# Linear attention block on eight cores: separate roots, identity products, later loads, a last stage by tile

## The chip, the cores and the metric

The kernel runs on the eight cores of one Trainium2 chip, four cores on each of two dies. Each core has TensorE (PE; its weight loads are PEld), VectorE (DVE), ScalarE (ACT), GpSimd (POOL) and SyncE (SP), which here only issues DMAs; each engine works through its own queue in order. The metric is the time of one execution on the device in microseconds, and it is that of the slowest core.

## The reference

For each of two batches of 2048 tokens of width 512 (16 heads of 32):

```python
xn = layer_norm(x, norm_g, norm_b)
q = softmax((xn @ Wq + bq) per head, axis=-1)      # over the 32 columns of a head
k = softmax((xn @ Wk + bk) per head, axis=tokens)  # over all 2048 tokens
v = (xn @ Wv + bv) per head
ctx = einsum('bnhd,bnhl->bhdl', k, v)
y = einsum('bnhd,bhdl->bnhl', q, ctx)
scale, shift = split(silu(cond) @ emb_W + emb_b)
h = layer_norm(y, sn_g, sn_b) * (1 + scale) + shift
out = x + cond * (silu(h) @ out_W + out_b)
```

## The kernel before

Four cores share a batch. Each core reads all 2048 tokens of it (16 tiles of 128, loaded as 8 pairs), because the softmax of the keys runs over all tokens, and writes its own 512 tokens (tiles 0 to 3, `NT = 4`). Products that need accuracy are split into float16 halves: `z` (the normalised x) and each weight have a high and a low part, and three products replace one.

*Making z.* For each pair, VectorE computes mean and variance (`stats_x`, `aggregate_x`), GpSimd the root (`root_x`, lines 367 to 380; pairs 2 and 3 in one call of four columns), ScalarE z in float32 (`normalise_tile`), VectorE its high part (`high_z`, line 607), GpSimd the low part (`low_z_first`, line 314, by tile up to tile 7; `low_z`, line 321, by pair behind). Tiles 0 to 3 are turned by TensorE (`turn_z`) and kept by ScalarE (`keep_zT`); the others by DMA transposes that SP issues (line 255), each behind its low part. SP's queue also holds the loads: x pairs 1 to 5, Wq, the front half of emb_W and x pair 6 ahead of the transposes, x pair 7 ahead of tile 7's, Wv behind tile 11's.

*Keys.* `first_group_k` makes the keys of tiles 0 to 3; the loop `h = 1` to `3` (lines 1057 to 1065) makes those of four tiles each, in four blocks `j` of 12 products (`product_k`). Groups of products that need little stand in this loop at fixed places: `spread_size(1)` after (1, 1) spreads the largest entry of Wq over all partitions and waits for a diagonal that VectorE writes on line 699; `spread_bias(0)` after (2, 3) spreads `t_bias`, the bias of the queries, which VectorE sums on lines 647 to 653. `bias_k` computes the bias of the keys, one input chunk a call. ScalarE's keys (`keep_k`), column maxima on VectorE (`column_max`) and the preparation of Wq stand in those engines' queues at the places (h, j) that the code lists.

*Queries and context.* `product_q` makes the queries of four tiles. Then TensorE accumulates G = z' exp(k) over 16 tiles (`product_g`, line 1012), while ScalarE and VectorE make the exponentials and SP transposes them. `product_ctx` multiplies G by Wv; ahead of its first part, four products of `s_diag` (sums of the softmax on a diagonal) with the row `vb_row` add the bias of the values (line 1106). `scale_ctx` divides by the sums and masks the heads.

*Last stage.* `product_y` makes y of four tiles; VectorE takes statistics, GpSimd's `root_y` the roots of two tiles at a time, ScalarE normalises tiles 0 to 2 and VectorE tile 3, TensorE turns two tiles (`turn_pair`), ScalarE applies silu on pieces of 256 columns, VectorE splits them (`high_s`, `low_s`), and TensorE makes the output products (`out_high` line 1147, `out_low` line 1154, line 1198 for tile 3). `finish` adds the residual, and SP stores.

## Time and profile before

| | us |
|---|---|
| three runs: lowest, median, highest | 158.34, 159.04, 159.14 |
| the profiled execution | 158.41 |
| its span on the slowest core (core 1) | 156.4 |
| spans of the other cores | 154.2 to 155.1 |
| busy on the slowest core: PE, DVE, ACT, POOL | 137.8, 115.5, 68.9, 62.4 |

The rows further down have times in us from the span's start; "x24" is a count of instructions, and brackets hold the idle time ahead of the first and what ended it. PEclk is the granted clock of TensorE as a share of 2.4 GHz: 1.00 or 0.50 (1.2 GHz), and a mean where it changed inside a window.

### The profile page before, as it was taken

The numbers are of one execution on the slowest core, as the hardware profiler recorded it, in microseconds if no ns is written. First come the engines' busy times: TensorE is split into PE (matmuls) and PEld (weight loads), VectorE is DVE, ScalarE is ACT, GpSimd is POOL, SyncE is SP. The second block draws the span as 40 slices with busy tenths as digits, with TensorE's granted clock in tenths as the row PEclk, the third lists the DMA queues.
The fourth block names the chain that finished last, engine by engine and source line by source line (L and its number), as shares of the span: only waits on it lengthen the run. The fifth ranks groups of instructions, "written<-read, shape, count | busy, mean of one in ns | idle before, by whom it ended". The sixth has DMA issues, their size and how long they took to land.

```text
span 156.4 us, 2098 instructions; the slowest of 8 cores (154.2 to 156.4 us)
## 1 busy us (share of the span) xinstructions
PE 137.8 (88%) x737; PEld 79.4 (51%) x737; DVE 115.5 (74%) x223; ACT 68.9 (44%) x118; POOL 62.4 (40%) x71
## 2 busy tenths in 40 slices
PE   0488999809999997999999999999999999949992
PEld 0477688703354443444444444484454588924461
DVE  0599989599986499658798999999945633636752
ACT  3056339290565621377957961048009110263400
POOL 4354778676155000000077993994960000240000
PEclk9999999995799999999999999999999999996999
DMA  3999977989870988836654606610670000000033
GB/s 109 275 298 319 260 304 203 193 198 177 115 250 20 192 129 237 245 117 115 119 99 86 123 0 118 127 27 2 132 137 0 0 4 0 0 0 0 0 138 134
DMA packets 34638, 19.56 MB, mean 125 GB/s; under 512 B 29987, under 2 KB 30275, under 8 KB 34628
## 3 DMA queue, kind: packets, MB, share of 16 engines
q1 hardware_dynamic: 34576, 19.40, 52.1%
q8 instruction: 6, 0.10, 0.3%
q10 hardware_dynamic: 52, 0.02, 0.1%
q14 instruction: 4, 0.03, 0.1%
HBM read 11.03 MB, written 1.05 MB: 77 GB/s over the span
## 4 chain that ended last, share of the span: by engine, by line
PE 65%; DVE 12%; POOL 6%; DMA 6%; issue 4%; ACT 4%; SPq 1%; POOLq 0%; DVEq 0%; ACTq 0%
PE ps L1012 27%; PE ps L969 15%; PE ps L944 7%; PE ps L1147 4%; DMA zT<-z 3%; DVE bn L598 3%; DMA x_own<-in_x 3%; PE ps L1109 2%; POOL root L376 2%; POOL z L314 2%; DVE wq L738 2%; PE ps L1198 2%; PE ps L1154 2%; ACT wq L460 2%; DVE t_bias L650 1%
## 5 line engine op out<-in xcount | busy, mean ns | idle before, releaser
L969 PE MATMUL ps<-zT,wk 128*128 128x512 f16 (+1 forms) x240 | 47.8, 365 | 5.6 <-DMA zT<-z 4.8
L1012 PE MATMUL ps<-zT,z 128*128 128x512 f16 x192 | 42.4, 379 | 0.0
L969 PEld LDWEIGHTS ps<-zT,wk 128*128 128x128 f16 x240 | 25.2, 106 | 27.4 <-issue 10.3
L1012 PEld LDWEIGHTS ps<-zT,z 128*128 128x128 f16 x192 | 18.8, 98 | 21.5
L470 ACT ACTIVATE kT<-ps,inv_k 128x512 f32<-128x512 f32 x16 | 10.8, 683 | 21.2 <-PE ps L969 21.2
L333 POOL TENSOR_TENSOR x_ring<-x_ring,q_max 128x512 f32<-128x512 f32 x4 | 5.3, 1331 | 31.1 <-DVE q_max L687 31.1
L621 DVE TENSOR_REDUCE k_max<-kT 128x1 f32<-128x512 f32 x16 | 10.9, 679 | 7.8 <-ACT kT L470 7.7
L640 DVE TENSOR_TENSOR raw_c<-z_sb,raw_c 128x512 f16<-128x512 f32 x16 | 15.6, 996 | 1.0 <-ACT raw_c L492 0.9
L434 ACT ACTIVATE z_sb<-x_ring,nmr,root 128x512 f32<-128x512 f32 x12 | 9.1, 805 | 7.6 <-POOL nmr L380 7.6
L492 ACT ACTIVATE raw_c<-z_sb 128x512 f16<-128x512 f32 x16 | 10.1, 630 | 4.2 <-DMA zT<-raw_c 3.7
L607 DVE TENSOR_SCALAR z<-x_ring,root,nmr 128x512 f16<-128x512 f32 x12 | 10.1, 890 | 2.4 <-POOL nmr L380 2.4
L321 POOL TENSOR_TENSOR z<-z_sb,z 128x1024 f16<-128x1024 f32 x4 | 8.8, 2204 | 7.0 <-DVE z L607 5.4
L487 ACT ACTIVATE z_sb<-kT,m_neg 128x512 f32<-128x512 f32 x16 | 11.4, 710 | 0.2 <-DVE m_neg L634 0.2
L314 POOL TENSOR_TENSOR z<-z_sb,z 128x512 f16<-128x512 f32 x8 | 9.3, 1184 | 4.1 <-ACT z_sb L434 4.1
L944 PE MATMUL ps<-wq,zT 128*128 128x512 f16 x48 | 10.7, 379 | 0.0
L413 POOL TENSOR_SCALAR y_half_v<-y_mv 128x2 f32<-128x2 f32 x2 | 0.5, 234 | 20.6 <-DVE y_mv L888 20.6
L364 POOL TENSOR_SCALAR wv<-wv,cols 128x512 f32<-128x512 f32 x4 | 7.7, 1945 | 2.2 <-DVE t_bias L653 2.2
L1147 PE MATMUL ps<-wo,raw_a 128*128 128x512 f16 x24 | 7.2, 458 | 1.1 <-DVE raw_a L900 1.1
L500 ACT ACTIVATE x_ring<-ps 128x512 f32<-128x512 f32 x4 | 2.3, 596 | 12.6 <-PE ps L1022 12.6
L598 DVE BATCH_NORM_STATS2 bn<-x_ring 128x6 f32<-128x512 f32 x12 | 7.6, 678 | 0.0
L944 PEld LDWEIGHTS ps<-wq,zT 128*128 128x128 f16 x48 | 4.6, 98 | 6.0 <-DVE x_ring L682 0.5
L962 PE MATMUL ps<-cols,raw_a 128*128 128x1 f32 x32 | 6.4, 324 | 1.3 <-DMA raw_a<-in_Wk 1.3
(125 smaller groups left out, 200.5 us busy)
## 6 DMA issues: line engine op xcount, KB each, us to landing
x_ring<-in_x SPq DMA_DIRECT2D x6, 512.0 KB, 9.6
raw_a<-in_Wk SPq DMA_DIRECT2D x4, 256.0 KB, 5.8
raw_b<-in_Wq SPq DMA_DIRECT2D x1, 1024.0 KB, 15.9
raw_c<-in_emb_W SPq DMA_DIRECT2D x1, 1024.0 KB, 19.4
wv<-in_Wv SPq DMA_DIRECT2D x1, 1024.0 KB, 7.4
raw_a<-in_emb_W SPq DMA_DIRECT2D x1, 1024.0 KB, 8.6
raw_b<-in_out_W SPq DMA_DIRECT2D x1, 1024.0 KB, 8.4
out_own<-z_sb SPq DMA_DIRECT2D x3, 256.0 KB, 2.4
```

Of the source, the lines that this page charges most:

```text
L314: pool.tensor_tensor(zl[:, t, :], z_sb[:, t // 2 % 2, t % 2, :], zh[:, t, :], ALU.subtract).then_inc(S["zl_first"], 1)
L470: act.activation(kT[:, j, h * W:(h + 1) * W], ps[:, K_BANK + j, :], ACT.Identity, scale=inv_k[:, 0:1]).then_inc(S["k_ready"], 1)
L487: act.activation(ek[:, n % ES, :], kT[:, j, h * W:(h + 1) * W], ACT.Exp, bias=m_neg[:, j:j + 1], accum_out=s_part[:, j, h:h + 1]).then_inc ...
L492: act.activation(eT[:, n % ES, 0, :], ek[:, n % ES, :], ACT.Copy).then_inc(S["eh_ready"], 1)
L598: dve.bn_stats(bn6[:, t % TG, :], x_of(g)[:, u, :]).then_inc(S["x_stats"], 1)
L607: dve.tensor_scalar(zh[:, t, :], x_of(g)[:, t % 2, :], root[:, t:t + 1], nmr[:, t:t + 1], ALU.mult, ALU.add).then_inc(S["zh_ready"], 1)
L621: dve.tensor_reduce(k_max[:, j, h:h + 1], kT[:, j, h * W:(h + 1) * W], AX.X, ALU.max).then_inc(S["kmax_done"], 1)
L640: dve.tensor_tensor(eT[:, n % ES, 1, :], ek[:, n % ES, :], eT[:, n % ES, 0, :], ALU.subtract).then_inc(S["el_ready"], 1)
L944: last = pe.matmul(ps[:, bank, :], part(j), w[:, s, j, :], start=(n == 0), stop=(n == 3 * C - 1))
L969: last = pe.matmul(ps[:, K_BANK + j, first:end], wk[:, s, i, j * P:(j + 1) * P], zT[:, zT_slot(h), sz, i, first:end], start=(begins and i ...
L1012: last = pe.matmul(ps[:, G_BANK + c, :], z[:, t, c * P:(c + 1) * P], e[:, s, t % TG, :], start=(t == 0 and n == 0), stop=(t == 2 * NP - 1 ...
L1147: pe.matmul(ps[:, y_bank(t), :], silu_of(0, t, j), wo[:, s, j, :], start=(j == 0 and s == 0), stop=False)
```

## The change

- `root_x(2, 4)` on GpSimd becomes `root_x(2, 3)` and `root_x(3, 4)`; `ROOTS` counts them.
- On TensorE, 24 products of the identity with itself (128 columns, float16) stand ahead of `first_group_k`, where `bias_k(2)` stood; that moves behind `turn_z(3)`.
- Three loads are issued later: the front of emb_W behind tile 11's transpose, x pair 7 behind tile 7's instead of ahead of it, Wv behind the last transpose of z.
- `spread_bias(0)` moves from (2, 3) to (3, 1), and ScalarE's `keep_bias(0)` from (3, 0) to (3, 2).
- The bias of the values leaves TensorE: VectorE prepares `mask_r` (head mask over sums) and `vb_mask` (head mask times bias), and multiplies and adds on two blocks at a time.
- The last stage goes by `LAST_STEPS`: tile 0, tile 1, then tiles 2 and 3. Roots, transposes, silu and the splitting follow these steps (pieces of 128, 128 and 256 columns), TensorE finishes tile 0, then tile 1, then tile 2, and `normalise_last` moves behind the fifth `high_s`.

The diff, without the renamed semaphores and index arithmetic that follow from it:

```diff
-        s_diag = sb("s_diag", [P, C, P])
+        mask_r = sb("mask_r", [P, C, P])
...
-        ROOTS = (1, 2, 3, 3, 4, 4, 5, 5)
+        ROOTS = (1, 2, 3, 4, 5, 5, 6, 6)
...
+        LAST_STEPS = ((0, 1), (1, 2), (2, 4))
...
-            sp.dma_start(emb_parts[0], chunked(emb_W)[:, 0:C // 2, :]).then_inc(S["emb_front_in"], 16)
             load_x(6)
 
             for t in range(TG, 2 * NP):
-                if t == FIRST - 1:
+                if t == FIRST:
                     load_x(7)
...
                 if t == 3 * TG - 1:
-                    sp.dma_start(wv[:, :, :], chunked(Wv)).then_inc(S["wv_in"], 16)
-
+                    sp.dma_start(emb_parts[0], chunked(emb_W)[:, 0:C // 2, :]).then_inc(S["emb_front_in"], 16)
+
+            sp.dma_start(wv[:, :, :], chunked(Wv)).then_inc(S["wv_in"], 16)
...
-            root_x(2, 4)
+            root_x(2, 3)
+            root_x(3, 4)
             for t in range(4, FIRST):
                 low_z_first(t)
...
-            for h in range(NO):
-                root_y(h)
+            for n in range(3):
+                root_y(n)
...
-                    elif (h, j) == (3, 0):
+                    elif (h, j) == (3, 2):
                         keep_bias(0, qb_row[:, :], 1.0)
...
-            keep_bias(1, vb_row[:, :], Z_SCALE)
+            keep_bias(1, vb_row[:, :], 1.0)
...
             normalise_y(0)
             normalise_y(1)
-            silu(0)
-            silu(1)
+            for j in range(C):
+                silu(0, j)
+            for j in range(2):
+                silu(1, j)
             normalise_y(2)
-            for n in range(2, NO * C):
-                silu(n)
+            for j in range(2, C):
+                silu(1, j)
+            for j in range(C):
+                silu(2, j)
...
-            for j in range(C):
-                dve.tensor_scalar(s_diag[:, j, :], ident[:, :], s_col[:, j:j + 1], None, ALU.mult).then_inc(
-                    S["s_diag_ready"], 1)
...
+            for j in range(C):
+                dve.tensor_scalar(mask_r[:, j, :], head_mask[:, :], r_s[:, j:j + 1], None, ALU.mult).then_inc(
+                    S["mask_r_ready"], 1)
+            dve.wait_ge(S["bias_ready"], 2)
+            dve.tensor_tensor(vb_mask[:, :, :], vb_row[:, :].rearrange("p (j c) -> p j c", j=C),
+                              head_mask[:, :].rearrange("p (o c) -> p o c", o=1).broadcast_to([P, C, P]),
+                              ALU.mult).then_inc(S["vb_masked"], 1)
...
-            def scale_ctx(j):
-                dve.wait_ge(S["ctx_done"], j // 2 + 1)
-                dve.scalar_tensor_tensor(out=ctx_bd[:, j, :], in0=ctx_block(j), scalar=r_s[:, j:j + 1],
-                                         in1=head_mask[:, :], op0=ALU.mult, op1=ALU.mult).then_inc(S["ctx_ready"], 1)
...
+            def scale_ctx(n):
+
+                dve.wait_ge(S["ctx_done"], n + 1)
+                dve.tensor_tensor(ctx_bd[:, 2 * n:2 * n + 2, :], ctx_pair(n), mask_r[:, 2 * n:2 * n + 2, :],
+                                  ALU.mult).then_inc(S["ctx_step"], 1)
+
+            def add_value_bias(n):
+                dve.wait_ge(S["ctx_step"], n + 1)
+                dve.tensor_tensor(ctx_bd[:, 2 * n:2 * n + 2, :], ctx_bd[:, 2 * n:2 * n + 2, :],
+                                  vb_mask[:, 2 * n:2 * n + 2, :], ALU.add).then_inc(S["ctx_ready"], 1)
...
             stats_y(0)
+            aggregate_y(0)
             stats_y(1)
-            aggregate_y(0)
             aggregate_y(1)
...
             high_s(0)
-            normalise_last()
-            for n in range(1, NO * C):
+            for n in range(1, 3 * C):
                 high_s(n)
                 low_s(n - 1)
-            low_s(NO * C - 1)
+                if n == C:
+                    normalise_last()
+            low_s(3 * C - 1)
...
                 turn_z(2)
                 turn_z(3)
+                pe.wait_ge(wk_in[2], 16)
+                pe.wait_ge(wk_in[3], 16)
+                bias_k(2)
                 bias_k(3).then_inc(S["kb_done"], 1)
...
+            def warming_products(count):
+
+                for n in range(count):
+                    pe.matmul(ps[:, K_BANK, 0:P], ident16[:, :], ident16[:, :], start=True, stop=True)
...
             turn_z(1)
-            pe.wait_ge(wk_in[2], 16)
-            pe.wait_ge(wk_in[3], 16)
-            bias_k(2)
+            warming_products(24)
             first_group_k()
...
                     if (h, j) == (1, 1):
                         spread_size(1)
-                    elif (h, j) == (2, 3):
+                    elif (h, j) == (3, 1):
                         spread_bias(0)
...
-                    for j in range(C):
-                        pe.matmul(ctx_block(j), s_diag[:, j, :], vb_row[:, j * P:(j + 1) * P], start=(j % 2 == 0),
-                                  stop=False)
...
-            turn_pair(0)
+            turn_step(0)
             pe.wait_ge(S["wo_lo"], 1)
-            for j in range(C):
-                pe.wait_ge(S["sh_ready"], j + 1)
-                for t in range(2):
+            for t in range(NT - 1):
+                for j in range(C):
+                    pe.wait_ge(S["sh_ready"], C * last_step(t) + j + 1)
                     out_high(t, j)
-                if j == 1:
-                    turn_pair(1)
-            for t in range(2):
-                out_low(t)
-            for t in range(2, NT - 1):
-                for j in range(C):
-                    pe.wait_ge(S["sh_ready"], C * (t // 2) + j + 1)
-                    out_high(t, j)
+                    if (t, j) == (0, 0):
+                        turn_step(1)
+                    elif (t, j) == (1, 1):
+                        turn_step(2)
                 out_low(t)
```

## Rows read from the trace of the kernel before

**Rows 1.** Spans of all cores and their mean granted clock.

```profile
core 1: 156.4 us, clock 0.967
...
core 4: 155.1 us, clock 0.989
```

**Rows 2.** Chain of waits, core 1: start, us, what.

```profile
82.48 20.72 PE ps L1012 x96
...
125.21 0.89 PE ps L1106 x8
```

**Rows 3.** TensorE's timeline, core 1: start, us, instructions, idle before and releaser.

```profile
35.57 8.22 PE L969 MATMUL ps<-zT,wk 128*128 128x512 f16 x24 [4.79 <-DMA zT<-z]
43.63 0.38 PE L1027 MATMUL ps<-diag,ones 128*128 128x128 f32 x2
43.85 15.70 PE L969 MATMUL ps<-zT,wk 128*128 128x512 f16 x72
60.42 1.12 PE L1038 MATMUL ps<-t_bias,ones 128*128 128x512 f32 x2 [0.87 <-DVE t_bias L653]
```

**Rows 4.** TensorE's timeline of core 0, then one row of core 5.

```profile
42.24 0.49 PE L1027 MATMUL ps<-diag,ones 128*128 128x128 f32 x2 [0.91 <-DVE diag L699]
...
59.67 1.12 PE L1038 MATMUL ps<-t_bias,ones 128*128 128x512 f32 x2 [1.40 <-DVE t_bias L653]
...
35.40 6.77 PE L969 MATMUL ps<-zT,wk 128*128 128x512 f16 x24 [4.49 <-DMA zT<-z]
```

**Rows 5.** VectorE's timeline, the diagonal: core 1, then core 4.

```profile
42.01 0.29 DVE L699 TENSOR_SCALAR diag<-ident,stat 128x128 f32<-128x128 f32 x1
...
42.85 0.29 DVE L699 TENSOR_SCALAR diag<-ident,stat 128x128 f32<-128x128 f32 x1
```

**Rows 6.** Windows of core 1, the last of core 5 (columns: busy per engine, PEclk, DMA).

```profile
36.00:38.00 2.00, 2.00 (x6) 0.71 (x5) 2.00 (x7) 0.00 (x0) 0.93 (x1) 0.50 1.20 196
...
40.00:42.00 2.00, 2.00 (x7) 0.75 (x6) 1.91 (x4) 1.11 (x2) 0.00 (x0) 0.64 0.80 115
...
38.00:40.00 2.00, 2.00 (x10) 0.85 (x9) 1.97 (x5) 0.38 (x1) 1.56 (x4) 0.92 0.93 179
```

**Rows 7.** GpSimd's timeline, core 1.

```profile
6.38 0.19 POOL L372 TENSOR_SCALAR half_v<-mv 128x2 f32<-128x2 f32 x1 [3.51 <-DVE mv L602]
...
7.65 0.20 POOL L380 TENSOR_TENSOR nmr<-root_t,root 128x2 f32<-128x2 f32 x1
...
18.90 0.60 POOL L372 TENSOR_SCALAR half_v<-mv 128x4 f32<-128x4 f32 x1 [0.15 <-DVE mv L602]
...
22.87 2.45 POOL L314 TENSOR_TENSOR z<-z_sb,z 128x512 f16<-128x512 f32 x2 [0.93 <-ACT z_sb L434]
```

**Rows 8.** VectorE's timeline, core 1, 15 to 31 us.

```profile
18.73 2.71 DVE L738 SCALAR_TENSOR_TENSOR wk<-raw_a,norm_top,wk 128x512 f16<-128x512 f32 x4
21.98 3.63 DVE L607 TENSOR_SCALAR z<-x_ring,root,nmr 128x512 f16<-128x512 f32 x4 [0.55 <-POOL nmr L380]
```

**Rows 9.** Instructions of line 255, the transposes of z.

```profile
L255 SPq DMA_TRANSPOSE zT<-z x12: 1218/1276/2176, 24.1 to 53.3; - x12
...
DMA to landing us min/median/max: 3.2/3.3/5.6
```

**Rows 10.** Last stage: timelines of VectorE, ScalarE, TensorE (core 1), TensorE (core 3).

```profile
132.11 1.13 DVE L875 SCALAR_TENSOR_TENSOR ctx_bd<-ps,r_s,head_mask 128x128 f32<-128x128 f32 x4 [0.91 <-PE ps L1109]
...
133.82 0.70 DVE L884 BATCH_NORM_STATS2 y_bn<-ps 128x6 f32<-128x512 f32 x1 [0.58 <-PE ps L1132]
...
137.32 1.45 ACT L559 ACTIVATE kT<-ps,y_nmr,y_root 128x512 f32<-128x512 f32 x2 [1.57 <-POOL y_nmr L420]
...
139.51 1.02 ACT L566 ACTIVATE kT<-ps,mod_ab 128x256 f32<-128x256 f32 x2 [0.75 <-PE ps L1138]
...
140.61 3.46 PE L1147 MATMUL ps<-wo,raw_a 128*128 128x512 f16 x8 [1.14 <-DVE raw_a L900]
...
140.59 1.93 PE L1147 MATMUL ps<-wo,raw_a 128*128 128x512 f16 x8 [1.14 <-DVE raw_a L900]
```

More of the change, by code:

```diff
@@ L150, in linear_attention_block @@
         fo = z_sb
+        vb_mask = t_bias[:, 0, :].rearrange("p (j c) -> p j c", j=C)
         ek = z_sb[:, :, :, :].rearrange("p a u c -> p (a u) c")
@@ L191, in ctx_block, with ctx_pair @@
             return ps[:, CTX_BANKS[j // 2], j % 2 * P:(j % 2 + 1) * P]
+        def ctx_pair(n):
+            return ps[:, CTX_BANKS[n], 0:2 * P].rearrange("p (j c) -> p j c", j=2)
         def qT_bank(t):
@@ L557, in normalise_y, with silu @@
             def normalise_y(t):
-                act.wait_ge(S["ystat_ready"], t // 2 + 1)
+                act.wait_ge(S["ystat_ready"], last_step(t) + 1)
                 act.activation(n_sb[:, t, :], ps[:, y_bank(t), :], ACT.Identity, bias=y_nmr[:, t:t + 1],
                                scale=y_root[:, t:t + 1]).then_inc(S["n_act"], 1)
-            def silu(n):
-                h, j = divmod(n, C)
-                act.wait_ge(S["n_turned"], h + 1)
-                act.activation(s_sb[:, h, j, :], turned(h, j), ACT.Silu, bias=mod_ab[:, C + j:C + j + 1],
+            def silu(n, j):
+                first, end = LAST_STEPS[n]
+                act.wait_ge(S["n_turned"], n + 1)
+                source = turned(first, j) if n < 2 else ps[:, NT_BANK + 2 + j // 2, j % 2 * 2 * P:(j % 2 + 1) * 2 * P]
+                act.activation(s_sb[:, first // 2, j, first % 2 * P:first % 2 * P + (end - first) * P], source,
+                               ACT.Silu, bias=mod_ab[:, C + j:C + j + 1],
                                scale=mod_ab[:, j:j + 1]).then_inc(S["s_ready"], 1)
@@ L891, in normalise_last, with piece @@
                 t = NT - 1
-                dve.wait_ge(S["ystat_ready"], NO)
+                dve.wait_ge(S["ystat_ready"], 3)
                 dve.tensor_scalar(n_sb[:, t, :], ps[:, y_bank(t), :], y_root[:, t:t + 1], y_nmr[:, t:t + 1],
                                   ALU.mult, ALU.add).then_inc(S["n_dve"], 1)
+            def piece(n):
+                step, j = divmod(n, C)
+                first, end = LAST_STEPS[step]
+                return first // 2, j, slice(first % 2 * P, first % 2 * P + (end - first) * P)
             def high_s(n):
-                h, j = divmod(n, C)
+                h, j, c = piece(n)
                 dve.wait_ge(S["s_ready"], n + 1)
-                dve.tensor_scalar(sT[:, 0, h, j, :], s_sb[:, h, j, :], top_r[:, 3:4], None,
+                dve.tensor_scalar(sT[:, 0, h, j, c], s_sb[:, h, j, c], top_r[:, 3:4], None,
                                   ALU.mult).then_inc(S["sh_ready"], 1)
             def low_s(n):
-                h, j = divmod(n, C)
+                h, j, c = piece(n)
                 dve.wait_ge(S["sh_ready"], n + 1)
-                dve.scalar_tensor_tensor(out=sT[:, 1, h, j, :], in0=s_sb[:, h, j, :], scalar=top_r[:, 3:4],
-                                         in1=sT[:, 0, h, j, :], op0=ALU.mult, op1=ALU.subtract).then_inc(
+                dve.scalar_tensor_tensor(out=sT[:, 1, h, j, c], in0=s_sb[:, h, j, c], scalar=top_r[:, 3:4],
+                                         in1=sT[:, 0, h, j, c], op0=ALU.mult, op1=ALU.subtract).then_inc(
                     S["sl_ready"], 1)
@@ L1137, in turn_n @@
                 for j in range(C):
-                    last = pe.transpose(turned(t // 2, j)[:, t % 2 * P:(t % 2 + 1) * P], n_sb[:, t, j * P:(j + 1) * P],
+                    last = pe.transpose(turned(t, j), n_sb[:, t, j * P:(j + 1) * P],
                                         ident[:, :])
@@ L1165, in _, with turn_step @@
             product_y(3)
-            def turn_pair(h):
-                for t in range(2 * h, 2 * h + 2):
+            def turn_step(n):
+                for t in range(*LAST_STEPS[n]):
                     pe.wait_ge(S["n_act"], min(t + 1, NT - 1))
```

50 lines of the change are left out of this document (29 added, 21 removed).

## The prediction

> **What bounds the kernel now.** I read the spans of the cores first, then the chain of waits, then each engine in order of time around the few places where TensorE stands still. The kernel takes as long as its slowest core: core 1 with 156.4 us, the next is core 4 with 155.1 [rows 1]. The profiled execution took 158.41 us, so 2.0 us lie outside the span. From the query products on, the chain is TensorE's own work without a gap [rows 2], so a microsecond counts where TensorE waits or runs at its lower clock.
>
> There are three such places. First, the key products of group 1 (loop `h = 1`) wait 4.79 us for the transposed z of tiles 4 to 7 and then run slowly: 24 products of 512 columns take 8.22 us, 0.34 us each, against 15.70 / 72 = 0.218 us each afterwards [rows 3]. The granted clock shows why: after the idle stretch it is at 0.5 (1.2 GHz), and by the mean of 0.64 from 40 to 42 us it is back at 2.4 GHz at 41.4 us on core 1, 5.8 us after work resumed; on core 5, which resumed at 35.40 us [rows 4], the mean of 38 to 40 us is 0.92, so it was back at 38.3 us, 2.9 us after resuming [rows 6]. Second, the products of `spread_bias(0)` wait 0.87 us on core 1 and 1.40 us on core 0 for VectorE's `t_bias` [rows 3, 4]. Third, the last stage: core 1's first eight output products take 3.46 us, 0.43 us each, the pace of the lower clock; core 3's take 1.93 us [rows 10]. Core 1 is slowest because its clock fell there.
>
> A fourth place carries my forecast. In the middle of group 1, after `product_k(1, 1)`, TensorE must do `spread_size(1)`, which needs the diagonal that VectorE writes on line 699. It is written by 42.30 us on core 1 and by 43.14 us on core 4 [rows 5]. Core 1's product starts at 43.63 us, 1.3 us later [rows 3]; core 0, whose group 1 began earlier, already waits 0.91 us there and starts at 42.24 us [rows 4]. So half of group 1 can be brought forward by 1.3 us at most, and on core 0 not at all.
>
> **The change part by part.**
>
> *Loads later.* The transposes of tiles 4 to 7 take 1.28 us each to issue at the median and 2.18 us at most, and land after 3.3 us at the median and 5.6 us at most [rows 9]. With the front of emb_W out of the queue ahead of them and the load of x pair 7 behind tile 7's transpose, I give them the median figures. Tile 7's low part then leaves GpSimd at 23.9 us (below) and four steps of 2.45 / 2 = 1.2 us [rows 7], near 28.7 us; its transpose starts at about 28.8 us and lands at about 32.1 us. Group 1 begins near 32.3 us instead of 35.57 us, and its first 24 products end, at 0.218 us each, near 37.5 us. The front of emb_W takes the place in the queue that Wv had and is read behind `sum_bias(0)`, some 20 us later; Wv and what follows on SP's queue are read in the second half of the kernel. I cost these delays at nothing; if emb_W came too late, VectorE's in-order queue would hold the key maxima behind it.
>
> *Roots apart.* GpSimd can't begin pair 2's root before its own low parts of tiles 2 and 3 end, and then it runs beside VectorE's four steps of line 738, which last until 21.44 us [rows 8]. There its two-operand steps take 0.60 us [rows 7] where the same step of an undisturbed root takes 0.19 us, and a root of two columns lasts 6.38 to 7.85 = 1.47 us undisturbed [rows 7]. So pair 2's root ends where line 738 lets it, about 21.7 us, and gains only some 0.25 us: now VectorE's high parts start at 21.98 us [rows 8]. Pair 3's root then follows on GpSimd, again beside VectorE (now the high parts of tiles 4 and 5), and the low parts of tiles 4 to 7, which started at 22.87 us [rows 7], start behind it: at 23.2 us if nothing is blocked, at 23.9 us if each short step waits for the VectorE step beside it. VectorE's high parts of tiles 6 and 7 need pair 3's root too and stand in VectorE's order ahead of everything up to the diagonal. So the diagonal moves by -0.2 us (undisturbed, with the first root early) to +1.0 us. I take +0.9 us, because the 0.60 us row is the nearest one.
>
> The Trainium skill (SBUF — State Buffer, "Who interferes with whom") says that VectorE and GpSimd share a pair of ports as a lock, and that the one that issues second is blocked for the whole instruction of the other. By that rule the delay is near 0.9 us and the result 158.4 us; without it the delay would be about zero and the result 157.5 us. The 0.60 us beside 0.19 us agrees with the rule.
>
> *Identity products.* Twenty-four products of 128 columns lie where `bias_k(2)` lay, and the first key products run at the higher clock sooner. ScalarE keeps the transposes of tiles 2 and 3 only behind z of tiles 4 and 5 in its own order, so an earlier TensorE waits for it. I cost them at 0; they would save or cost up to 1 us if that cover were gone.
>
> *The new wait.* TensorE reaches `spread_size(1)` near 37.5 us and waits for the diagonal until 42.30 + 0.9 = 43.2 us on core 1. Queued behind it are the other 24 key products of group 1, and then all of TensorE's work. Such a stretch of more than 5 us is longer than the 4.79 us after which the clock was down at 35.57 us, so those 24 products run at the lower clock for 2.9 to 5.8 us after they resume, and lose half of that, 1.5 to 2.9 us; I take 2.2 us. On core 1 group 1 ends at 43.2 + 0.4 + 24 x 0.218 + 2.2 = 51.0 us instead of 43.85 + 5.2 = 49.1 us: +1.9 us. On cores whose product already follows its diagonal at once, as core 0's does and as I assume for core 4, it is 0.9 + 2.2 = +3.1 us.
>
> *Bias products moved to (3, 1).* Two 0.5 us products stay the same work. Their wait goes: -0.87 us on core 1, -1.4 us on the others [rows 3, 4], since they now come 72 products, or 72 x 0.218 = 15.7 us, after the end of group 1, and `t_bias` came 60.42 - 49.1 = 11.3 us after it.
>
> *Value bias on VectorE.* TensorE loses the eight passes of line 1106: -0.89 us [rows 2]. In their place VectorE does, for two blocks at a time, a product and a sum of 256 columns, one behind the other. The row nearest by kind is line 875, 1.13 / 4 = 0.28 us for 128 columns [rows 10]; for 256 I estimate 0.4 us, four of them 1.6 us, of which two lie behind the last context product. TensorE then waits about 0.5 us for the second pair inside `product_y(0)`. Net -0.4 us (bounds 0 and -0.9). The masks are made while VectorE waits for TensorE and cost nothing; the new wait for ScalarE's `vb_row` ahead of them holds the scale and low part of out_W and the copies of G behind it on VectorE, and would cost what it lasts beyond that, were `vb_row` late.
>
> *Last stage by tile.* Tile 0's first output product needs only tile 0's mean and root, but ScalarE still does both normalisations ahead of the first silu, and GpSimd's two roots run one after the other; so the first silu comes at 133.82 - 0.4 = 133.4 (tile 0's y) + 0.85 (its statistics, 0.70 and a short step [rows 10]) + 2 x 1.5 (roots, 1.47 [rows 7]) + 0.75 (normalising tile 1, 1.45 / 2 [rows 10]) + 0.2 (waits) = 138.2 us instead of 139.51 us [rows 10]. That is 1.3 us, of which 0.4 us is the gain just counted; narrower pieces add some 0.2 us. Against these 1.1 us stand 0.45 us for the four transposes of tile 1 that now lie behind the start (four products of 128 columns, as the eight passes of line 1106 / 2) and 0.4 us, an estimate, for waits on the low parts of the last pieces. Net -0.25 us (bounds +0.6 and -1.1). With less standing still before the output products, I expect no fall of the clock there: -1.5 us (3.46 - 1.93) on core 1 alone [rows 10].
>
> **Sum.** Core 1: +1.9 - 0.9 - 0.4 - 0.25 - 1.5 = -1.2, so 155.2 us. Core 4: +3.1 - 1.4 - 0.4 - 0.25 = +1.05, so 156.2 us. The slowest core stays where it was, 156.2 to 156.4 us, on another core. Against 158.41 us that is 158.3 us; the runs shown have their median at 159.04 us, and with eight cores one will get more than 2.2 us of lower clock, so I say 158.4 us. The gain at the transposes is given back as a wait at `spread_size(1)`.
>
> **Rivals.** (a) *The wait is cheap*: VectorE is not delayed (-0.9) and the clock is back in 2.9 us on all cores (-0.7): 156.8 us. For it speaks the quick return of core 5 [rows 6]; against it the blocked 0.60 us [rows 7]. (b) *The transposes come no earlier*: other traffic keeps them at 5.6 us, TensorE reaches the product near 43 us as now and nothing runs slowly behind it. Core 4 then has +0.9 - 1.4 - 0.65 = -1.15, core 1 -3.0; the slowest is near 154.2 us, so 156.3 us. The median landing of 3.3 us [rows 9] speaks against it. (c) *Slower*: the clock falls once more in the last stage of a core that is late already. Its place is the first output products, its price 1.5 us, and it decides when TensorE's transposes of tile 0 and its first two products don't keep the clock up: 158.4 + 1.5 = 159.9 us. One core of eight shows it now.
>
> **How the numbers follow.** Forecast 0.44 (157.5 to 159.3 us for itself), (a) 0.22, (b) 0.10, (c) 0.24. A measurement of this kernel can tell about 0.5%, 0.8 us, from no change; the middle of the runs shown is about 158.7 us. Under 157.9 us lie 0.10 of the forecast's chance, 0.18 of (a), 0.09 of (b): faster 0.37. Over 159.5 us lie 0.04 of the forecast and 0.22 of (c): slower 0.26. The rest, 0.37, is the same. The range from (b) to just above (c) is 156.2 to 160.4 us.
>
> **What would show it.** Right: an idle stretch of 4 us or more ahead of the products of line 1027 at `spread_size(1)`, released by line 699; a granted clock of 0.5 behind it; group 1 starting before 33 us; no wait at line 1038. Wrong: the diagonal done before 41 us, a clock at 1.0 throughout group 1, or group 1 starting after 35 us.

## The result and the profile after

The changed kernel takes 157.4 us at the median of 20 executions, the kernel before 158.58 us in the same comparison; the ratio of the executions compared is 0.9913, with a 95% interval of 0.9894 to 0.9932. It is faster by 0.9%. The forecast was 158.4 us, a time that can't be told from no change; the measured time lies in its range, 1.0 us under the forecast. In some executions (among them 5 of 46 of the kernel before in the later comparisons, 2 of 20 of the changed kernel, 35 of 37 of the five kernels with one edit on it and 3 of 6 of the last combination) several cores ran their whole span at a mean granted clock of some 0.83, most of them in 164 to 179 us; such executions are in no ratio here, and of the five kernels with one edit on the changed one only the spans of the other cores are used, called the cores read.

The profiled execution took 156.97 us, so 2.07 us lie outside the longest span. Its spans, with the granted clock (answers to [rows 1]):

```profile
core 0: 152.2 us, clock 0.989
...
core 2: 154.9 us, clock 0.977
core 3: 152.7 us, clock 0.977
...
core 7: 154.9 us, clock 0.977
```

Five cores lie between 152.2 and 153.0 us, core 5 at 153.9, cores 2 and 7 at 154.9. What parts them is group 1 of the keys: the bias products at its end start at 66.84 us on core 2 and at 64.12 us on core 0, 2.72 us apart, as the two spans are 2.7 us apart. TensorE's timeline of core 2, then of core 0 (start, us, instructions, idle before and releaser; line 1008 holds the key products, 1069 the product for the sizes, 1085 the bias products; answers to [rows 3, 4]):

```profile
33.24 5.34 PE L1008 MATMUL ps<-zT,wk 128*128 128x512 f16 x24 [2.73 <-ACT kT L483]
42.98 0.80 PE L1069 MATMUL ps<-diag,ones 128*128 128x128 f32 x2 [4.40 <-DVE diag L718]
43.57 23.44 PE L1008 MATMUL ps<-zT,wk 128*128 128x512 f16 x96
66.84 1.02 PE L1085 MATMUL ps<-t_bias,ones 128*128 128x512 f32 x2
...
34.17 7.03 PE L1008 MATMUL ps<-zT,wk 128*128 128x512 f16 x24 [3.58 <-DMA zT<-z]
43.08 0.49 PE L1069 MATMUL ps<-diag,ones 128*128 128x128 f32 x2 [1.88 <-DVE diag L718]
43.40 20.88 PE L1008 MATMUL ps<-zT,wk 128*128 128x512 f16 x96
64.12 1.02 PE L1085 MATMUL ps<-t_bias,ones 128*128 128x512 f32 x2
```

On both cores TensorE waits at the product for the sizes of pair 1 until VectorE's diagonal is there, and resumes at 43 us. But the 96 key products behind it take 23.44 us on core 2 and 20.88 us on core 0. The windows show the clock (busy time per engine, then PEclk; core 2, then core 0; answers to [rows 6]):

```profile
33.00:36.00 3.00, 2.76 (x13) 1.30 (x14) 3.00 (x4) 2.61 (x5) 2.57 (x2) 1.00 0.42 142
...
43.00:46.00 3.00, 3.00 (x8) 1.42 (x9) 3.00 (x6) 1.10 (x2) 1.43 (x1) 0.50 0.72 147
46.00:49.00 3.00, 3.00 (x9) 1.10 (x8) 1.43 (x2) 0.09 (x1) 2.12 (x2) 0.55 0.59 193
...
36.00:39.00 3.00, 3.00 (x11) 1.13 (x10) 3.00 (x9) 0.35 (x1) 1.79 (x2) 0.67 1.17 66
...
43.00:46.00 3.00, 2.92 (x15) 1.50 (x16) 3.00 (x7) 1.20 (x2) 1.33 (x1) 1.00 0.68 116
```

Core 0's clock was down (0.67 from 36 to 39 us) in the *first* half of group 1, ahead of the product. That cost nothing: those 24 products took 7.03 instead of 5.34 us and filled time in which TensorE would have waited. Core 2's clock stayed at 1.00 in the first half and was at 0.50 (1.2 GHz) *behind* the wait, where 23.44 - 20.88 = 2.56 us of it go straight to the end. Core 7 is like core 2, cores 1, 3, 4 and 6 are like core 0, and on core 5 the clock fell at both places.

In the chain of waits of core 2, the diagonal is the last thing that TensorE waits for until the last stage (answers to [rows 2, 5]):

```profile
42.64 0.30 DVE diag L718
42.98 0.80 PE ps L1069 x2
43.78 23.23 PE ps L1008 x96
```

The diagonal starts 0.15 to 0.84 us later than before on the eight cores, 0.51 us in the mean (42.77 against 42.26 us). Part of this is scatter: in the ten traces here with the roots together the mean lies between 42.26 and 42.68 us, in the four with them apart between 42.77 and 42.99 us. The timelines of core 2 show where it comes from (GpSimd, then VectorE; answers to [rows 7, 8]): pair 2's root runs beside VectorE, its second and fourth steps take 0.66 and 0.73 us, while the first and fourth steps of pair 3's root take 0.19 us each. VectorE then waits 0.88 us for pair 3's root ahead of its last two high parts, and ends them at 26.24 us, where the four high parts of core 2 ended at 25.58 us before: 0.66 us, and this core's diagonal is 0.65 us later. The low parts of tiles 4 to 7 begin at 23.50 us (22.87 us on core 1 before).

```profile
19.05 0.66 POOL L385 TENSOR_SCALAR root_t<-mv 128x2 f32<-128x2 f32 x1
...
20.94 0.73 POOL L391 TENSOR_TENSOR nmr<-root_t,root 128x2 f32<-128x2 f32 x1
21.75 0.19 POOL L383 TENSOR_SCALAR half_v<-mv 128x2 f32<-128x2 f32 x1
...
23.36 0.19 POOL L391 TENSOR_TENSOR nmr<-root_t,root 128x2 f32<-128x2 f32 x1
23.50 4.86 POOL L325 TENSOR_TENSOR z<-z_sb,z 128x512 f16<-128x512 f32 x4
...
21.70 1.00 DVE L626 TENSOR_SCALAR z<-x_ring,root,nmr 128x512 f16<-128x512 f32 x2
23.59 2.65 DVE L626 TENSOR_SCALAR z<-x_ring,root,nmr 128x512 f16<-128x512 f32 x2 [0.88 <-POOL nmr L391]
```

The last stage, TensorE of core 2 (lines 1173 products of y, 1188 first output products, 1235 the last ones; answers to [rows 10]):

```profile
135.96 2.01 PE L1173 MATMUL ps<-ctx_bd,x_ring 128*128 128x128 f32 x16
...
140.23 0.59 PE L1188 MATMUL ps<-wo,raw_a 128*128 128x512 f16 x2 [1.47 <-DVE raw_a L938]
...
149.35 2.78 PE L1235 MATMUL ps<-wo,raw_a 128*128 128x256 f16 x24
```

From the end of y to the first output product are 2.26 us, and from there to line 1235's first product 9.12 us, without a wait. The granted clock from 133 to 151 us is 1.00 on all eight cores; before it was 0.91 on core 1.

### The profile page after: what moved, and what is told of

Read it like the earlier page. It is cut to its first block, busy times and chain, and to the rows that moved or that the text cites. A ratio compares the mean times of both kernels' runs of the same rounds, so it can differ in the third digit from the quotient of the medians.

```text
span 154.9 us, 2153 instructions; the slowest of 8 cores (152.2 to 154.9 us)
## 1 busy us (share of the span) xinstructions
PE 134.6 (87%) x753; PEld 78.4 (51%) x753; DVE 118.5 (76%) x232; ACT 70.0 (45%) x122; POOL 65.1 (42%) x79
## 3 DMA queue, kind: packets, MB, share of 16 engines
HBM read 11.03 MB, written 1.05 MB: 78 GB/s over the span
## 4 chain that ended last, share of the span: by engine, by line
PE 66%; DVE 12%; POOL 7%; DMA 5%; issue 4%; SPq 2%; ACT 1%; DVEq 0%; POOLq 0%
PE ps L1054 27%; PE ps L1008 18%; PE ps L983 7%; DMA x_own<-in_x 5%; DVE bn L617 4%; PE ps L1188 3%; DVE z L626 3%; PE ps L1150 2%; POOL root L387 2%; PE ps L1235 2%; PE ps L1195 2%; POOL z L325 1%; DVE size_c L723 1%; DVE k_max L640 1%; SPq L249 1%
## 5 line engine op out<-in xcount | busy, mean ns | idle before, releaser
L1008 PE MATMUL ps<-zT,wk 128*128 128x512 f16 (+1 forms) x240 | 45.1, 349 | 4.4 <-ACT kT L483 2.7
L1008 PEld LDWEIGHTS ps<-zT,wk 128*128 128x128 f16 x240 | 24.0, 101 | 24.9 <-issue 7.4
L447 ACT ACTIVATE z_sb<-x_ring,nmr,root 128x512 f32<-128x512 f32 x12 | 9.1, 804 | 12.2 <-POOL nmr L391 12.2
L626 DVE TENSOR_SCALAR z<-x_ring,root,nmr 128x512 f16<-128x512 f32 x12 | 10.9, 947 | 2.8 <-POOL nmr L391 2.7
L426 POOL TENSOR_SCALAR y_half_v<-y_mv 128x1 f32<-128x1 f32 (+1 forms) x3 | 0.7, 235 | 19.3 <-DVE y_mv L921 19.2
L1188 PE MATMUL ps<-wo,raw_a 128*128 128x512 f16 x24 | 6.0, 379 | 1.5 <-DVE raw_a L938 1.5
L349 POOL TENSOR_TENSOR x_ring<-x_ring,q_inv 128x512 f32<-128x512 f32 x4 | 6.0, 1520 | 2.6 <-DVE q_inv L714 2.6
## 6 DMA issues: line engine op xcount, KB each, us to landing
raw_b<-in_out_W SPq DMA_DIRECT2D x1, 1024.0 KB, 12.2
```

The lines of the kernel that those rows point to most:

```text
L626: dve.tensor_scalar(zh[:, t, :], x_of(g)[:, t % 2, :], root[:, t:t + 1], nmr[:, t:t + 1], ALU.mult, ALU.add).then_inc(S["zh_ready"], 1)
L1008: last = pe.matmul(ps[:, K_BANK + j, first:end], wk[:, s, i, j * P:(j + 1) * P], zT[:, zT_slot(h), sz, i, first:end], start=(begins and i ...
L1188: pe.matmul(ps[:, y_bank(t), :], silu_of(0, t, j), wo[:, s, j, :], start=(j == 0 and s == 0), stop=False)
```

## The experiments

The span of one core in one execution depends on where its clock fell. So two numbers are given for each kernel: the ratio to the kernel before, which goes by the slowest core, and the mean span over all cores of the executions that are in the ratio, in which such falls average out. The latter is 155.4 us for the kernel before (38 executions of the later comparisons) and 153.6 us for the changed one (17 executions); it has no interval.

### One part at a time, on the kernel before

**The three loads later, alone.**

```diff
-            sp.dma_start(emb_parts[0], chunked(emb_W)[:, 0:C // 2, :]).then_inc(S["emb_front_in"], 16)
...
-                if t == FIRST - 1:
+                if t == FIRST:
                     load_x(7)
...
-                    sp.dma_start(wv[:, :, :], chunked(Wv)).then_inc(S["wv_in"], 16)
+                    sp.dma_start(emb_parts[0], chunked(emb_W)[:, 0:C // 2, :]).then_inc(S["emb_front_in"], 16)
...
+            sp.dma_start(wv[:, :, :], chunked(Wv)).then_inc(S["wv_in"], 16)
```

> The kernel before with the three loads moved and nothing else. Theory A (the product at (1, 1) holds group 1 until VectorE's diagonal): group 1 begins 1 to 2 us earlier, the wait at spread_size(1) grows by as much, its start moves by no more than the 1.3 us that core 1 has there, and the time changes by -0.3 to +0.5 us, ratio 0.998 to 1.003. Theory B (the transposes are what the change wins by): the time falls by 1 us or more, ratio 0.994 or below.

Measured: slower, ratio 1.0059 (1.0037 to 1.0081), above theory A's upper end; mean span 156.7 us, +1.3. Group 1 starts at 32.1 to 33.5 us on the eight cores, in the mean 2.6 us earlier than before. TensorE of core 4 (line 1027 is the product for the sizes here):

```profile
32.14 5.34 PE L969 MATMUL ps<-zT,wk 128*128 128x512 f16 x24 [1.33 <-DMA zT<-z]
42.39 0.80 PE L1027 MATMUL ps<-diag,ones 128*128 128x128 f32 x2 [4.91 <-DVE diag L699]
42.98 17.88 PE L969 MATMUL ps<-zT,wk 128*128 128x512 f16 x72
```

The earlier start becomes a wait of 4.91 us for the diagonal, whose time the loads don't touch, and the 72 products behind it take 17.88 instead of 15.70 us. The granted clock is 0.5 behind the wait on seven of the eight cores, which theory A had left out. The first wait has only been exchanged for a second one in a worse place: the slow products no longer end in time that would be idle anyway.

**The bias products moved to (3, 1), alone.**

```diff
-                    elif (h, j) == (2, 3):
+                    elif (h, j) == (3, 1):
                         spread_bias(0)
-                    elif (h, j) == (3, 0):
+                    elif (h, j) == (3, 2):
                         keep_bias(0, qb_row[:, :], 1.0)
```

> The kernel before with spread_bias(0) moved to (3, 1) and keep_bias(0) to (3, 2). Theory A: the wait of 0.9 to 1.4 us ahead of the two bias products is gone on every core and nothing takes its place, so the time falls by 0.9 to 1.4 us, ratio 0.991 to 0.994. Theory B: the wait only moves to the exponentials behind it, ratio 0.998 to 1.002.

Measured: 157.26 us, ratio 0.9919 (0.9884 to 0.9953), as theory A has it; mean span 154.3 us, -1.1. TensorE of core 2, the bias products, which wait no longer, and the first output products:

```profile
64.13 1.02 PE L1038 MATMUL ps<-t_bias,ones 128*128 128x512 f32 x2
...
139.05 3.15 PE L1147 MATMUL ps<-wo,raw_a 128*128 128x512 f16 x8 [1.13 <-DVE raw_a L900]
```

So the wait for `t_bias`, 0.86 to 1.40 us and 1.24 us in the mean of the eight cores before, was worth nearly its full length. The second row shows the other price that the old last stage asks: eight products in 3.15 us, where a core whose clock doesn't fall needs 1.93 us [rows 10]. The mean clock from 133 to 151 us is 0.91 on two cores here.

**The value bias on VectorE, alone** (the masks `mask_r` and `vb_mask`, `scale_ctx` by pairs, `add_value_bias`, no products with `s_diag`).

```diff
-                    for j in range(C):
-                        pe.matmul(ctx_block(j), s_diag[:, j, :], vb_row[:, j * P:(j + 1) * P], start=(j % 2 == 0),
-                                  stop=False)
...
+            def add_value_bias(n):
+                dve.wait_ge(S["ctx_step"], n + 1)
+                dve.tensor_tensor(ctx_bd[:, 2 * n:2 * n + 2, :], ctx_bd[:, 2 * n:2 * n + 2, :],
+                                  vb_mask[:, 2 * n:2 * n + 2, :], ALU.add).then_inc(S["ctx_ready"], 1)
```

> The kernel before with the value bias on VectorE. Theory A: TensorE loses 0.89 us and waits about 0.5 us for the second pair inside product_y(0): -0.4 us, ratio 0.997. Theory B: the wait takes it all back, ratio 0.999 to 1.001; or there is no wait and it is -0.9 us, ratio 0.994.

Measured: no difference, ratio 0.9988 (0.9955 to 1.0021); mean span 155.2 us, -0.2. The interval holds theory A and both forms of theory B but the gain of 0.9 us, so it does not decide between them. TensorE of core 0, then the two steps for one pair on VectorE in the changed kernel:

```profile
132.77 2.31 PE L1146 MATMUL ps<-ctx_bd,x_ring 128*128 128x128 f32 x16 [0.28 <-DVE ctx_bd L890]
...
141.02 3.41 PE L1161 MATMUL ps<-wo,raw_a 128*128 128x512 f16 x8 [1.14 <-DVE raw_a L918]
```

```profile
133.15 0.42 DVE L900 TENSOR_TENSOR ctx_bd<-ps,mask_r 128x256 f32<-128x256 f32 x1
133.60 0.43 DVE L905 TENSOR_TENSOR ctx_bd<-ctx_bd,t_bias 128x256 f32<-128x256 f32 x1
```

The steps cost the 0.4 us each that was estimated, and TensorE waits 0.28 us. What is left of the 0.89 us of products [rows 2] is too little for this comparison, in which the clock fell in the last stage of three cores (3.41 us).

**The last stage by tile, alone.**

```diff
-            for h in range(NO):
-                root_y(h)
+            for n in range(3):
+                root_y(n)
...
+            for j in range(C):
+                silu(0, j)
...
-            turn_pair(0)
+            turn_step(0)
...
+                    if (t, j) == (0, 0):
+                        turn_step(1)
```

> The kernel before with the last stage by tile. Theory A: the first output product comes some 1.1 us earlier after product_y(0), 0.45 us of transposes and some waits come in behind it, and the clock falls on fewer cores there: -0.3 to -1.2 us, ratio 0.992 to 0.998. Theory B (the rival of the prediction): the smaller pieces make TensorE wait for VectorE's low parts and the clock falls there as before: 0 to +1 us.

Measured: the largest single gain, 156.58 us, ratio 0.986 (0.9826 to 0.9893); mean span 153.9 us, -1.5. This is more than theory A's 1.2 us. TensorE of core 1:

```profile
135.57 2.01 PE L1152 MATMUL ps<-ctx_bd,x_ring 128*128 128x128 f32 x16
...
139.84 0.59 PE L1167 MATMUL ps<-wo,raw_a 128*128 128x512 f16 x2 [1.47 <-DVE raw_a L919]
...
148.95 2.78 PE L1214 MATMUL ps<-wo,raw_a 128*128 128x256 f16 x24
```

From the end of y to the first output product are 2.26 us; in the kernel before, core 3's y ends at 136.93 us and its first output product starts at 140.59 us [rows 10], 3.66 us. From the first output product to the last group are 9.11 us, against 8.68 us. The net gain without any clock is 1.40 - 0.43 = 0.97 us. And no core's clock falls in the last stage any more, where it fell on 1, 4, 2 and 3 of eight in the profiled executions of the kernel before, of the loads alone, the bias products alone and the value bias alone: 10 of 32 cores at 1.2 to 1.6 us each. In 36 of 38 executions of the kernel before some core has the low mean clock that core 1 shows in [rows 1], 0.967 or 0.968; that its last stage is the cause there too is inferred, as only the profiled executions have windows. The slowest core exceeds the mean core by 1.3 us before and by 0.55 us here.

### Taking one part back out of the changed kernel

**Roots of pairs 2 and 3 together again.** Two kernels have this same edit.

```diff
-            root_x(2, 3)
-            root_x(3, 4)
+            root_x(2, 4)
```

> The changed kernel with the roots of pairs 2 and 3 in one call again. Theory A (the second root delays VectorE's chain to the diagonal by 0.15 to 0.84 us by the two traces, but also delays group 1): the diagonal comes 0.5 us earlier, the wait ahead of it grows or stays, time -0.5 to +0.5 us against the changed kernel, ratio 0.988 to 0.995. Theory B (separate roots bring z of pair 2 earlier and that is worth something): 0.5 to 1 us slower than the changed kernel, ratio 0.995 to 0.998.

> The changed kernel with the roots of pairs 2 and 3 taken together again, nothing else. If the roots apart cost what the diagonal shows (it begins 0.15 to 0.84 us later on the eight cores), the wait at the product for the sizes of pair 1 gets that much shorter on every core and the time falls by 0.1 to 0.5 us: 0.987 to 0.991. If taking them apart is what brings group 1 forward (its transposes are issued sooner), group 1 begins 0.5 us or more later, and the time is the same or up to 0.8 us longer: 0.991 to 0.997.

Measured: 157.39 us in the one execution in which every core is read; the cores read of all executions of both kernels have a mean span of 154.0 us, against 153.7 us for the changed kernel by the same count. TensorE of the second kernel, core 2, then core 0:

```profile
33.53 5.34 PE L1007 MATMUL ps<-zT,wk 128*128 128x512 f16 x24 [2.21 <-ACT kT L482]
42.88 0.80 PE L1068 MATMUL ps<-diag,ones 128*128 128x128 f32 x2 [4.01 <-DVE diag L717]
...
32.23 5.34 PE L1007 MATMUL ps<-zT,wk 128*128 128x512 f16 x24 [1.28 <-DMA zT<-z]
...
43.11 22.94 PE L1007 MATMUL ps<-zT,wk 128*128 128x512 f16 x96
```

With the roots together the diagonal starts 0.3 us sooner in the mean of the eight cores (42.45 us against 42.77 us), but group 1 starts sooner too, at 33.2 us in the mean against 34.0 us. So the wait ahead of group 1 is shorter (1.2 to 2.2 us on the six cores read, 2.7 to 5.0 us in the changed kernel), the first half runs at full clock on five of these six, and the wait for the diagonal is long. Behind it all six pay: 22.57 to 23.58 us for the 96 products. Neither expectation named this. That the time is the same or up to 0.8 us longer came true, but not for its reason: taking the roots apart does not bring group 1 forward, it puts it back by some 0.8 us (33.5 to 34.1 us in the four traces with the loads later and the roots apart, 32.9 to 33.2 us in three with them together). In the changed kernel the clock then falls, on six cores, at the place where it costs nothing; that the roots alone decide this is not shown, as the next run has them apart and pays behind the product. The size of the gain, 0.3 us from such a mix of executions, is not settled.

**No identity products.**

```diff
-            warming_products(24)
+            warming_products(0)
```

> The changed kernel without the 24 identity products. Theory A: the first 32 key products take 5 to 6 us instead of 3.7 to 4.4, ScalarE's queue hides it, group 1 starts within 0.3 us of where it did, and the time is the same, ratio 0.988 to 0.995. Theory B: the earlier clock is worth its 1.5 to 2.4 us: ratio 1.000 to 1.006.

Measured: the 18 cores read have a mean span of 154.65 us, 1.0 us over the changed kernel. The first 32 key products take 4.96 to 6.54 us on the four cores read of the trace, against 3.65 to 4.40 us with the identity products, as theory A has it. TensorE of core 2:

```profile
33.24 7.03 PE L1008 MATMUL ps<-zT,wk 128*128 128x512 f16 x24 [2.04 <-DMA zT<-z]
43.24 0.49 PE L1069 MATMUL ps<-diag,ones 128*128 128x128 f32 x2 [2.98 <-DVE diag L718]
43.56 22.57 PE L1008 MATMUL ps<-zT,wk 128*128 128x512 f16 x96
```

Here the clock fell ahead of the product and again behind it: 7.03 us, then 22.57 us. All four cores read pay behind the product (22.02 to 23.63 us), where three of eight do in the changed kernel. Group 1 starts at 33.7 us in the mean, no later than with them (34.0 us). So what they save is not the first key products' time but, if anything, the clock behind the product. The wait ahead of group 1 is 1.2 to 3.0 us on these four cores against 2.7 to 5.0 us, shorter as with the roots together; whether that is the way, no run here shows.

**The product for the sizes of pair 1 behind (1, 3) instead of (1, 1).** Two kernels have this same edit.

```diff
-                    if (h, j) == (1, 1):
+                    if (h, j) == (1, 3):
                         spread_size(1)
```

> The changed kernel with spread_size(1) behind product_k(1, 3) instead of (1, 1). Theory A (that product's wait for the diagonal holds what the earlier transposes win): no wait of over 0.5 us inside group 1, the clock doesn't fall in its second half, group 1 ends 3 us or more earlier than in the changed kernel on cores 2 and 7, and the time falls by 2 to 4 us against the changed kernel, ratio 0.968 to 0.980 to the kernel before. Theory B (the next wait, for tiles 12 to 15 or the scaled Wq, takes its place): ratio 0.986 to 0.993, as the changed kernel.

> The changed kernel with the product for the sizes of pair 1 behind the key products (1, 3) instead of (1, 1), nothing else. Theory A: the wait of 0.6 to 4.4 us on all eight cores goes, and with it the lower clock behind it on the slowest two or three: spans of 150.5 to 152 and a ratio of 0.960 to 0.972. Theory B (the wait only moves to another place): 0.985 to 0.992, as the changed kernel.

Measured: 153.74 us in the one execution in which every core is read, with all spans between 150.5 and 151.6 us. The cores read of all executions have a mean span of 151.2 us, 2.5 us under the changed kernel. TensorE of core 0 of the second kernel:

```profile
33.05 10.52 PE L1008 MATMUL ps<-zT,wk 128*128 128x512 f16 x48 [2.42 <-DMA zT<-z]
43.41 0.38 PE L1069 MATMUL ps<-diag,ones 128*128 128x128 f32 x2
...
54.65 5.34 PE L1008 MATMUL ps<-zT,wk 128*128 128x512 f16 x24 [0.49 <-DMA zT<-z]
...
74.09 5.35 PE L983 MATMUL ps<-wq,zT 128*128 128x512 f16 x24 [2.08 <-DVE x_ring L701]
```

All 48 products of group 1 run in one piece, on this core and core 2 at 0.219 us each, and the product for the sizes starts at 43.41 us without a wait; on the other four cores read of this trace the clock falls ahead of group 1 and the 48 take 12.1 to 12.2 us. Theory A of the expectation held in the spans. Nothing but the place of two products has changed: the wait, and the clock behind it, held back what the early parts gain. The last two rows show who takes its place on this core, the next transposed group for half a microsecond, and VectorE at the query products for 2.08 us.

### Combinations

**The three late edits on the kernel before** (bias products, value bias, last stage by tile; no change to loads, roots or identity products).

```diff
-                    elif (h, j) == (2, 3):
+                    elif (h, j) == (3, 1):
                         spread_bias(0)
...
-            for j in range(C):
-                dve.tensor_scalar(s_diag[:, j, :], ident[:, :], s_col[:, j:j + 1], None, ALU.mult).then_inc(
-                    S["s_diag_ready"], 1)
...
-            turn_pair(0)
+            turn_step(0)
```

> The kernel before with the bias products moved, the last stage by tile and the value bias on VectorE; loads, roots and bias_k as before and no identity products. Theory A (these three carry the gain, the loads cost): faster than the changed kernel, the product of the three ratios measured alone, 0.992 x 0.986 x 0.999 = 0.977, range 0.973 to 0.983. Theory B (the parts need each other): 0.988 to 0.993, as the changed kernel.

Measured: 155.78 us, ratio 0.9807 (0.9773 to 0.984); mean span 152.65 us. That is faster than the changed kernel (the intervals don't meet). The mean span falls by 2.75 us, near the sum of the three alone (1.1 + 0.2 + 1.5 = 2.8). The rest of the change, that is loads, roots and identity products, gives 1.0 us back.

**The same with the product for the sizes behind (1, 3), without and with the later loads.**

```diff
-                    if (h, j) == (1, 1):
+                    if (h, j) == (1, 3):
                         spread_size(1)
```

> The three late edits (bias products at (3, 1), last stage by tile, value bias on VectorE) on the kernel before, and the product for the sizes of pair 1 put behind the key products (1, 3) instead of (1, 1); loads, roots and identity products as before. Theory A (what the earlier loads gain is held up by that product's wait for VectorE's diagonal, and by the lower clock behind the wait): without the earlier loads the wait is only 0 to 1.4 us and the clock behind it stayed at 1.00, so moving the product gains at most the wait, 0.3 to 0.9 us on most cores: ratio 0.972 to 0.981 against 0.9807 for the three late edits alone. Theory B (the product's place doesn't matter, the end of group 1 is set by the loads of the next group): no change, 0.979 to 0.983, and a wait for a transposed group at h = 2 or 3 as long as the one removed.

> As the kernel before it in this batch (three late edits, product for the sizes of pair 1 behind (1, 3)), and the three loads later too; roots and identity products stay as before. Theory A: with no wait in the way the loads' 1.7 to 3.4 us earlier start of group 1 reaches the end, less what waits later for a transposed group or for the biases (0.5 us each on one core): 0.958 to 0.970, 1 to 2 us under the same kernel without the loads. Theory B (the loads cost by themselves, 0.6% alone on the kernel before, through what is loaded later): 0.980 to 0.990, with a longer wait for the embedding's or Wv's load further down.

Measured: 0.978 (0.9737 to 0.9822) without the loads and 0.9753 (0.9695 to 0.981) with them; mean spans 152.0 and 151.2 us. TensorE of core 2 without the loads, then with them:

```profile
36.32 12.16 PE L1007 MATMUL ps<-zT,wk 128*128 128x512 f16 x48 [4.91 <-DMA zT<-z]
...
64.08 1.02 PE L1076 MATMUL ps<-t_bias,ones 128*128 128x512 f32 x2
...
80.69 9.66 PE L1050 MATMUL ps<-zT,z 128*128 128x512 f16 x44
```

```profile
32.66 10.52 PE L1007 MATMUL ps<-zT,wk 128*128 128x512 f16 x48 [1.15 <-DMA zT<-z]
...
60.22 1.13 PE L1076 MATMUL ps<-t_bias,ones 128*128 128x512 f32 x2 [0.58 <-DVE t_bias L671]
...
73.78 5.35 PE L982 MATMUL ps<-wq,zT 128*128 128x512 f16 x24 [2.08 <-DVE x_ring L700]
78.97 11.39 PE L1050 MATMUL ps<-zT,z 128*128 128x512 f16 x52
```

Without the loads the ratio lies in theory A's range, though its interval reaches into theory B's; no transposed group is waited for later on any core, as theory B would have it, and the mean span is 0.65 us under that of the three late edits: theory A is the likelier, with a small gain. With them neither theory's size came out: no load further down is waited for, but the gain is under theory A's too. With the product out of the way the loads bring the bias products forward by 3.9 us (64.08 to 60.22), but only 1.7 us of it reach the context products (80.69 to 78.97): the queries wait 2.08 us for VectorE, whose order has the low parts of the key exponentials (line 658) ahead of line 700. On core 0 the clock falls behind that wait, 24 query products take 7.04 instead of 5.35 us, and it is the slowest core of this execution. In the ratios, which go by the slowest core, the two intervals overlap, so that the loads now gain something is seen in the mean span (0.7 us, three executions against six) and not shown for the time. Of the kernels with a ratio these two have the lowest, and both intervals lie under the changed kernel's; by the ratios the one with the loads is 1.6% faster than it.

## Why the prediction was right and wrong

*Forecast and sign.* The wait of the forecast is there on every core: TensorE stands at `spread_size(1)` until VectorE's diagonal is written, and what the loads bring forward ends there. But the sum came out at no change, with faster and same level at 0.37 each, and the kernel is 0.9% faster. Of the signs named, an idle stretch of 4 us or more is there on two cores only, the lower clock behind it on three, no wait at the bias products on all eight, and a start of group 1 before 33 us on none; on core 1 it started after 35 us, which was named as a sign of being wrong. Two terms of the sum were mis-sized, both towards a longer time.

*The step that failed: the lower clock behind the new wait on every core.* I put 2.2 us on all cores, because I expected the first half of group 1 at full clock and then an idle stretch of more than 5 us on every core. The waits were 0.59 to 4.40 us, and products ran slowly behind them on three cores, 2.56 us on core 2. On the other five the clock had fallen already in the wait ahead of group 1; there the slow products of the first half filled the wait, and the clock was back by the time the product came. My sum let the first wait go, and its low clock with it; it stayed, at 2.7 to 5.0 us, and with it the fall on six cores. Where the picture did come about, its size was right: cores 2 and 7, reckoned at about +1.05 us as core 4 was, ended 0.7 and 0.5 us later than before; core 0 ended 2.3 us earlier. As the time is that of the slowest core, two such cores of eight were enough to keep it near the forecast: that part is luck. With the loads alone, and with the roots together, that first wait is 1.2 to 2.4 us, and there the forecast's picture is right: products at the lower clock behind the diagonal on seven of eight and on six of six cores.

*The other mis-sized term: the last stage, -0.25 us.* The first output product comes 1.40 us sooner (I had 1.1 us from it), the four transposes cost 0.43 us as reckoned (0.45), and the 0.4 us that I added for waits on low parts did not occur: -0.97 us. The clock's fall there I counted on core 1 alone, because one profile showed it on one core. As far as the mean clocks tell, it falls on some core in 36 of 38 executions, and in 32 of these 38 the slowest core is one of those. That it falls no more takes up to 1.2 to 1.6 us from the slowest core of most executions, where I gave it no effect on the time. Rival (c), which put this fall into the changed kernel, did not happen on any core of its profiled execution.

*Group 1's start.* Forecast 32.3 us, measured 33.2 to 35.2 us, 34.0 us in the mean of the cores (35.5 us before); the loads alone gave 32.9 us in the mean, so the term was near for the loads and left out what the other early parts do. What they put back is the landing: the low parts of tile 7 end at 28.5 us in the mean and its transpose is issued by 30.5 us, no later than with the loads alone (28.7 and 30.7 us), but from there to group 1's first product are 3.5 instead of 2.25 us. In the other traces with the loads later this time is 2.9 to 3.3 us with the roots apart and 2.2 to 2.4 us with them together; why, no run here shows. The later start cost nothing in this kernel, since the wait behind took it up. Rival (b) had the transposes no earlier; the start moved by 1.5 us in the mean.

*Roots.* The diagonal moved by +0.15 to +0.84 us, inside the bounds of -0.2 to +1.0 us and under the +0.9 us taken. On core 2 two short steps of pair 2's root beside VectorE's line 757 took 0.66 and 0.73 us; pair 3's first step, which ran beside a high part, took 0.19 us, as did its last. The Trainium skill (SBUF — State Buffer, "Who interferes with whom"), by which VectorE and GpSimd exclude each other on a shared pair of ports, agrees with the steps of pair 2. Pair 3's root was blocked less than I reckoned: the low parts behind it begin at 23.4 to 24.2 us, on core 2 at 23.50 us instead of 23.9 us, which is where the rest of the 0.9 us went.

*Bias products.* Forecast -0.87 to -1.4 us, measured -1.1 us alone; the wait is gone on every core of the changed kernel. *Value bias.* Forecast -0.4 us with bounds 0 and -0.9; measured -0.2 us alone, not to be told from nothing. *Identity products.* Costed at 0 with up to 1 us either way; taking them out lost 1.0 us on the cores read, which the other runs do not confirm: the loads alone cost 1.3 us and all the early parts together 1.0 us, which leaves 0.3 us for roots and identity products.

*Delayed loads.* Costed at nothing, and no wait for emb_W or Wv appeared on TensorE, VectorE or ScalarE of any core. This held.

Rival (a), a cheap wait, came nearest in time (156.8 us), and for half of its reason: the low clock cost less, though not because it was short but because on five cores it fell where it did no harm.

## What to carry to other kernels

When a wait is taken away, look for the next operand on that engine's path that the change does not bring forward, here the diagonal for two small products in the middle of a group; an earlier start is worth something only once those products are out of the way. A stretch at the lower clock is free ahead of a wait and paid in full behind it, and the slowest of eight cores is mostly the one whose clock fell where it is paid, so such a fall is reckoned over all cores and several executions. Passing on smaller pieces at the head of a last stage brought more here than the products taken away.

## What had not been expected of the hardware

The same wait did not do the same on every core. In the changed kernel TensorE stood still for 2.83 us ahead of group 1 on core 5 and the 24 products behind took 7.03 us; after 3.56 us on core 7 they took 5.34 us, at full pace. In the old last stage the waits of 1.13 to 1.20 us around the transposes are the same on cores whose clock fell (3.15 to 3.52 us for eight products) and on those where it did not (1.93 us); in the last stage by tile a wait of 1.47 us was followed by no fall on any core of the changed kernel. What decides between the two is open; no run here was made to tell it.
